# Expert stage: the up bias as a 97th row of the product, and one Gelu for three blocks of up outputs

## The chip, the cores and the metric

One core of a Trainium2 chip. The metric is the time of the program on the device in microseconds (us), the median of several runs. Lower is better. The kernel takes 2218.14 us before the change (three runs, 2217.45 to 2220.81).

## The reference

A batch of 64 images and texts goes through an image tokenizer and a text tower, to 57 tokens of width 192 for each sample; then come attention and a mixture of experts. Only the last part matters here:

```python
xf = x.reshape(-1, 192)                            # 3648 tokens, after a layer norm
router_logits = einsum('th,eh->te', xf, Wr)        # 8 experts
topk_vals, topk_idx = top_k(router_logits, 2)
routing_weights = softmax(topk_vals)
h = einsum('th,efh->etf', xf, Wi) + bi[:, None, :] # up, F = 768, with the bias bi
h = gelu(h, approximate=False)
expert_out = einsum('etf,ehf->eth', h, Wo) + bo[:, None, :]   # down
out = sum over the token's two experts of routing_weight * expert_out
```

Everything is in 32-bit floats.

## The kernel before

`build_program` runs the stages one after the other: image, text, attention, routing and experts. The routing stage copies the row of each token into the regions of its two experts in `dispatch_dram`, and makes a table of **64 slots** (`SLOTS`). A slot is 128 rows of one expert; an expert has as many slots as its tokens need, one after the other, and slots that are left over stand at the end. The table holds, for each slot, the first row, the expert, and `changed`, which says whether the slot has another expert than the slot two before it.

`expert_stage` works through these slots. All weight buffers are double, by the parity of the slot. Each engine has its own program, with 8 slots written out ahead of, inside and behind a loop; they meet at semaphores alone.

- **SyncE (SP)** issues all loads, in the order that `load(s, i)` gives: up weights of slot s+1, down weights of slot s, the 128 rows of x of slot s+4. `load_up` (from L1988) first reads expert and `changed` from the table (L1984, L1985), then waits until the up product of slot s-2 is done (`up_done`, L1991; s is here the slot that is loaded) and until its Gelus are (`hidden_ready`, L1993); both free the buffers `up_w` and `up_b` of this parity. Each wait is followed by an increment of a semaphore that nobody waits for. It then issues `up_w` (L1995: 96 partitions, 6144 B in each) and `up_b` (L1998: 128 partitions, 24 B in each), with `cond=changed`: when the expert stays, no data is moved, and the semaphore `up_loaded` counts all the same. `load_down` (L2001) waits for `bias_added` and issues the down weights (L2006: 128 partitions, 5376 B in each); `load_rows` (L1976) issues the rows of x (L1981: 128 partitions, 776 B in each).
- **TensorE** runs, per slot, `up` (L2055), `turn` of the next slot (L2044) and `down_of` the slot before (L2068). `up` waits for `up_loaded` and for `xT_ready`, then, for each of six blocks of 128 outputs, multiplies two halves (`h`) of 96 input features into PSUM (L2063), three blocks to a bank; the trace shows each of these 12 products as two matmuls. `down_of` does six products of 128 x 192 (L2074), again two matmuls each.
- **ScalarE (ACT)** takes the six blocks with one Gelu each (L2110), adds `up_b` as a bias per partition, and increments `hidden_ready` each time.
- **VectorE (DVE)** copies the turned rows to `xT` (L2122), adds the down bias and multiplies by the routing weight (`weigh`, L2125 to L2137).
- **GpSimd (POOL)** adds the results to the output with an indirect DMA (L2037) on a queue of its own.

Of the kernel before, what the change touches and what calls it, by code (L numbers as in the profile page):

```python
# [11 lines left out]
ACT = mybir.ActivationFunctionType  # L12
# [4 lines left out]
HALF = D // 2  # L17
# [1596 lines left out]
EXPERTS = 8  # L1614
F = 768
ROUTE_TILES = 4
ROW = D + 2
SLOT = 128
# [295 lines left out]
def expert_stage(nc, io, slots, wait_carrier):  # L1914

    FB = F // 128
# [3 lines left out]
    HB = FB // 2  # L1920

    with ExitStack() as ctx:
        def sb(name, shape, dt=F32):
            return ctx.enter_context(nc.sbuf_tensor("moe_sb_" + name, shape, dt))
# [4 lines left out]
        def sem(name):  # L1929
            return ctx.enter_context(nc.semaphore("moe_" + name))  # L1930

        ident = sb("ident", [128, 128])
        up_w = sb("up_w", [HALF, 2, 2, F])
        up_b = sb("up_b", [128, 2, FB])
        down = sb("down", [128, 2, (FB + 1) * D])
        x = sb("x", [SLOT, AHEAD, ROW])
        xT = sb("xT", [HALF, 2, 2, SLOT])
        hidden = sb("hidden", [128, 2, FB, SLOT])
        biased = sb("biased", [SLOT, 2, D])
        result = sb("result", [SLOT, 2, D])  # L1940
        turned_ps = ps("turned_ps", [HALF, 2, 512])
        up_ps = ps("up_ps", [128, 4, 512])
        down_ps = ps("down_ps", [SLOT, 2, 512])

        ident_loaded = sem("ident_loaded")
        rows_loaded = [sem("rows_loaded_%d" % i) for i in range(AHEAD)]
        up_loaded = [sem("up_loaded_even"), sem("up_loaded_odd")]
        down_loaded = [sem("down_loaded_even"), sem("down_loaded_odd")]
# [2 lines left out]
        up_done = sem("up_done")  # L1951
# [14 lines left out]
        def use_of_pair(i, k):  # L1966

            return k * (AHEAD // 2) + (i // 2 + 1)
# [3 lines left out]
        @block.sync  # L1972
        def _(sp):
            sp.dma_start(ident[:], io["ident"]).then_inc(ident_loaded, 16)

            def load_rows(s, i):  # L1976
                row = sp.value_load(slots[0:1, 0, bass.ds(s, 1)], min_val=0, max_val=SPARE)  # L1977
                if reached(s, AHEAD):
                    sp.wait_ge(added, (s - (AHEAD - 1)) * 16)
                    sp.sem_inc(wait_carrier, 1)  # L1980
                sp.dma_start(x[:, i, :], io["dispatch"][bass.ds(row, SLOT), :]).then_inc(rows_loaded[i], 16)  # L1981

            def weights_of(s):
                expert = sp.value_load(slots[0:1, 1, bass.ds(s, 1)], min_val=0, max_val=EXPERTS - 1)  # L1984
                changed = sp.value_load(slots[0:1, 2, bass.ds(s, 1)], min_val=0, max_val=1)  # L1985
                return bass.ds(expert, 1), changed

            def load_up(s, par):  # L1988
                expert, changed = weights_of(s)
                if reached(s, 2):  # L1990
                    sp.wait_ge(up_done, (s - 1) * 2)  # L1991
                    sp.sem_inc(wait_carrier, 1)
                    sp.wait_ge(hidden_ready, (s - 1) * FB)  # L1993
                    sp.sem_inc(wait_carrier, 1)
                sp.dma_start(up_w[:, par].rearrange("p h f -> p (h f)"),  # L1995
                             io["up_w"][expert].rearrange("e p f -> p (e f)"), cond=changed
                             ).then_inc(up_loaded[par], 16)
                sp.dma_start(up_b[:, par], io["up_b"][expert].rearrange("e p f -> p (e f)"), cond=changed  # L1998
                             ).then_inc(up_loaded[par], 16)

            def load_down(s, par):  # L2001
                expert, changed = weights_of(s)
                if reached(s, 2):
                    sp.wait_ge(bias_added, s - 1)
                    sp.sem_inc(wait_carrier, 1)
                sp.dma_start(down[:, par], io["down_w"][expert].rearrange("e p f -> p (e f)"), cond=changed  # L2006
                             ).then_inc(down_loaded[par], 16)

            def load(s, i):

                if not (isinstance(s, int) and s + 1 >= SLOTS):
                    load_up(s + 1, (i + 1) % 2)
                load_down(s, i % 2)
                if not (isinstance(s, int) and s + LEAD >= SLOTS):
                    load_rows(s + LEAD, (i + LEAD) % AHEAD)

            load_rows(0, 0)
            load_up(0, 0)
            for s in range(1, LEAD):
                load_rows(s, s)  # L2020
            for i in range(AHEAD):
                load(i, i)
            with sp.Fori(1, ROUNDS - 1) as k:
                for i in range(AHEAD):
                    load(k * AHEAD + i, i)
            for i in range(AHEAD):
                load(SLOTS - AHEAD + i, i)
# [16 lines left out]
        def _(pe):  # L2044
            def turn(s, i, k):

                pe.wait_ge(rows_loaded[i], (k + 1) * 16)
                if reached(s, 2):
                    pe.wait_ge(xT_ready, s - 1)
                for h in range(2):  # L2050
                    last = pe.transpose(turned_ps[:, i % 2, h * SLOT:(h + 1) * SLOT],  # L2051
                                        x[:, i, h * HALF:(h + 1) * HALF], ident[:])
                last.then_inc(turned, 1)

            def up(s, i, k):  # L2055
                pe.wait_ge(up_loaded[i % 2], use_of_pair(i, k) * 32)
                pe.wait_ge(xT_ready, s + 1)
                for b in range(2):
                    if reached(s, 2):
                        pe.wait_ge(hidden_ready, (s - 2) * FB + (b + 1) * HB)  # L2060
                    for m in range(b * HB, (b + 1) * HB):
                        for h in range(2):
                            mm = pe.matmul(up_ps[:, (i % 2) * 2 + b, (m - b * HB) * SLOT:(m - b * HB + 1) * SLOT],  # L2063
                                           up_w[:, i % 2, h, m * 128:(m + 1) * 128], xT[:, i % 2, h, :],
                                           start=(h == 0), stop=(h == 1))
                    mm.then_inc(up_done, 1)

            def down_of(s, i, k):  # L2068
                pe.wait_ge(down_loaded[i % 2], use_of_pair(i, k) * 16)
                pe.wait_ge(hidden_ready, (s + 1) * FB)  # L2070
                if reached(s, 2):
                    pe.wait_ge(bias_added, s - 1)
                for m in range(FB):
                    mm = pe.matmul(down_ps[:, i % 2, 0:D], hidden[:, i % 2, m, :],  # L2074
                                   down[:, i % 2, m * D:(m + 1) * D], start=(m == 0), stop=(m == FB - 1))
                mm.then_inc(down_done, 1)
# [11 lines left out]
                    down_of(s - 1, AHEAD - 1, k - 1)  # L2088

            pe.wait_ge(ident_loaded, 16)  # L2090
            turn(0, 0, 0)
            for i in range(AHEAD):
                step(i, i, 0)
# [7 lines left out]
        @block.scalar  # L2101
        def _(act):
            def gelu(s, i, k):
                act.wait_ge(up_loaded[i % 2], use_of_pair(i, k) * 32)
                if reached(s, 2):
                    act.wait_ge(down_done, s - 1)
                for m in range(FB):
                    if m % HB == 0:
                        act.wait_ge(up_done, s * 2 + (m // HB + 1))
                    act.activation(hidden[:, i % 2, m, :],  # L2110
                                   up_ps[:, (i % 2) * 2 + m // HB, (m % HB) * SLOT:(m % HB + 1) * SLOT], ACT.Gelu,
                                   bias=up_b[:, i % 2, m:m + 1]).then_inc(hidden_ready, 1)

            over_slots(act, gelu)

        @block.vector
        def _(dve):
            def take_turned(s, i, k):
                dve.wait_ge(turned, s + 1)
                if reached(s, 2):  # L2120
                    dve.wait_ge(up_done, (s - 1) * 2)
                dve.tensor_copy(xT[:, i % 2], turned_ps[:, i % 2, 0:2 * SLOT].rearrange("p (h n) -> p h n", h=2)  # L2122
                                ).then_inc(xT_ready, 1)

            def weigh(s, i, k):  # L2125
# [14 lines left out]
            def step(s, i, k):  # L2140
# [6 lines left out]
                elif reached(s, 1):  # L2147
                    weigh(s - 1, AHEAD - 1, k - 1)

            take_turned(0, 0, 0)  # L2150
            for i in range(AHEAD):
                step(i, i, 0)
# [27 lines left out]
def _layouts(a):  # L2180
# [96 lines left out]
    out["img_scale3"] = np.tile(scale3, (2, 1))  # L2277

    out["router_w"] = a["L0_ffn_Wr"].reshape(EXPERTS, 2, HALF).transpose(2, 1, 0)
    out["up_w"] = a["L0_ffn_Wi"].reshape(EXPERTS, F, 2, HALF).transpose(0, 3, 2, 1).reshape(EXPERTS, HALF, 2 * F)  # L2280
    down_w = a["L0_ffn_Wo"].reshape(EXPERTS, D, F // P, P).transpose(0, 3, 2, 1).reshape(EXPERTS, P, -1)
    down_b = np.broadcast_to(a["L0_ffn_bo"][:, None, :], (EXPERTS, P, D))
    out["up_b"] = a["L0_ffn_bi"].reshape(EXPERTS, F // P, P).transpose(0, 2, 1)
    out["down_w"] = np.concatenate([down_w, down_b], 2)

    out["earlier"] = np.stack([np.triu(np.ones((PAIR, PAIR)), 1), np.ones((PAIR, PAIR))], 1).astype(np.float32)
# [25 lines left out]
```

## Time and profile before

| | |
|---|---|
| median of three runs | 2218.14 us |
| the profiled execution | 2219.94 us, its span 2217.8 us |
| TensorE busy in the span | 1923.1 us (87%), mean granted clock 0.927 |
| VectorE, ScalarE, GpSimd busy | 50%, 42%, 18% |
| expert stage | from 1826.8 us (its first load) to the end |
| loads of `up_w`, `down`, `x`, `up_b` | 64 issues each: 576.0, 672.0, 97.0 and 3.0 KB |

The span goes from the first to the last instruction of the profiled execution. Times in the rows further down are counted from its start. SPq is SyncE's own sequence of instructions, in which DMAs are issued; PEld is TensorE's weight load, which overlaps its matmuls (PE). In a row of the DMA view a share is that of all 16 DMA engines of the core in the stretch that was asked for.

### The profile page before, as it was taken

How to read it: one execution, taken by the hardware profiler on the slowest of the kernel's cores; microseconds unless marked ns; L12 is line 12 of the kernel's file. 1: busy time of each engine (PE TensorE's matmuls, PEld its weight loads, DVE VectorE, ACT ScalarE, POOL GpSimd, SP SyncE). 2: the span in 40 equal slices, each digit the busy share in tenths (PEclk: the TensorE clock that was granted, in tenths of full speed). 3: DMA queues.
4: the chain of work that ended last, by engine and by line, in shares of the span. 5: the costliest groups of instructions: out<-in, count | busy, mean ns of one | idle time of the engine just before them, and what ended most of it. 6: DMA issues, size and time to landing. Idle time of an engine off the chain costs nothing. (4 is left out here: it accounts for less than half of the span.)

```text
span 2217.8 us, 41566 instructions
## 1 busy us (share of the span) xinstructions
PE 1923.1 (87%) x14658; PEld 1487.6 (67%) x14658; DVE 1098.6 (50%) x2159; ACT 929.5 (42%) x1794; POOL 408.2 (18%) x405
## 2 busy tenths in 40 slices
PE   8999989659999994599999999999996619988888
PEld 4656555324454453378888888888886618888888
DVE  6999898056666665244444444444443421111111
ACT  2565555322222230546656655655651303323222
POOL 1000000040100000012121222222221661223223
PEclk9999999879999997789999999999998558989999
DMA  5687867420000001322222222222221224442432
GB/s 137 175 208 194 205 169 190 111 56 14 7 14 6 20 0 36 124 68 67 65 69 69 69 61 67 60 69 69 72 58 44 52 71 119 90 123 45 113 82 30
DMA packets 143009, 182.92 MB, mean 82 GB/s; under 512 B 15932, under 2 KB 114368, under 8 KB 140338
## 3 DMA queue, kind: packets, MB, share of 16 engines
q1 hardware_dynamic: 127766, 167.58, 28.0%
q0 software_dynamic: 15104, 13.58, 3.9%
q8 instruction: 75, 1.23, 0.2%
q14 instruction: 64, 0.52, 0.1%
HBM read 172.49 MB, written 63.08 MB: 106 GB/s over the span
## 5 line engine op out<-in xcount | busy, mean ns | idle before, releaser
L1608 DVE SCALAR_TENSOR_TENSOR img_sb_acc<-img_sb_y,img_sb_par,img_sb_acc 128x1152 f32<-128x1152 f32 x240 | 319.9, 1414 | 0.0
L2063 PE MATMUL moe_ps_up_ps<-moe_sb_xT,moe_sb_up_w 96*128 96x128 f32 x1536 | 200.6, 292 | 38.0 <-DMA moe_sb_up_b<-in_up_b 37.8
L2063 PEld LDWEIGHTS moe_ps_up_ps<-moe_sb_xT,moe_sb_up_w 96*128 96x128 f32 x1536 | 194.8, 206 | 44.2 <-issue 38.7
L2110 ACT ACTIVATE moe_sb_hidden<-moe_ps_up_ps,moe_sb_up_b 128x128 f32<-128x128 f32 x384 | 113.0, 365 | 252.3 <-PE moe_ps_up_ps L2063 252.3
L730 POOL TENSOR_TENSOR att_sb_v_rows<-att_sb_v_rows,att_sb_v_b 114x768 f32<-114x768 f32 x64 | 116.8, 1825 | 507.2 <-DMA att_sb_v_rows<-v_dram 507.2
L902 ACT ACTIVATE att_sb_big<-att_ps_ring_ps,att_sb_qk_b 128x228 f32<-128x228 f32 x256 | 168.4, 693 | 89.8 <-PE att_ps_ring_ps L781 89.6
L781 PE MATMUL att_ps_ring_ps<-att_sb_xnT_high,att_sb_qkv_w_high 128*128 128x228 f32 x768 | 193.3, 277 | 0.0
L781 PE MATMUL att_ps_ring_ps<-att_sb_xnT_high,att_sb_qkv_w_low 128*128 128x228 f32 x768 | 175.4, 310 | 17.8 <-ACT att_sb_big L902 7.4
L255 PE MATMUL txt_ps_ring_ps<-txt_sb_xnT,txt_sb_in_w 96*96 96x512 f32 x384 | 179.0, 613 | 11.2 <-DVE txt_sb_conv L383 9.0
L1356 PE MATMUL img_ps_ring<-img_sb_x,img_sb_w 45*64 45x288 f32 x1920 | 147.5, 462 | 13.3 <-ACT img_sb_tok L1540 7.1
L2037 POOL DMA_INDIRECT out_dram<-moe_sb_result,moe_sb_x x64 | 98.9, 1545 | 290.6 <-DVE moe_sb_result L2137 212.7
L781 PEld LDWEIGHTS att_ps_ring_ps<-att_sb_xnT_high,att_sb_qkv_w_high 128*128 128x128 f32 x768 | 149.3, 194 | 0.0
L255 PEld LDWEIGHTS txt_ps_ring_ps<-txt_sb_xnT,txt_sb_in_w 96*96 96x96 f32 x384 | 61.9, 167 | 124.9 <-issue 86.9
L781 PEld LDWEIGHTS att_ps_ring_ps<-att_sb_xnT_high,att_sb_qkv_w_low 128*128 128x128 f32 x768 | 118.6, 192 | 36.4 <-ACT att_sb_big L902 15.8
L2122 DVE COPY moe_sb_xT<-moe_ps_turned_ps 96x256 f32<-96x256 f32 x64 | 26.9, 421 | 228.9 <-PE moe_ps_turned_ps L2051 228.9
L2074 PE MATMUL moe_ps_down_ps<-moe_sb_down,moe_sb_hidden 128*128 128x192 f32 x768 | 138.2, 331 | 2.1 <-DMA moe_sb_down<-in_down_w 2.0
L821 PE MATMUL att_ps_out_ps<-att_sb_probsT,att_sb_v_rows 114*128 114x114 f32 (+1 forms) x1024 | 130.3, 274 | 5.3 <-DVE att_sb_probsT L1013 5.3
L1356 PEld LDWEIGHTS img_ps_ring<-img_sb_x,img_sb_w 45*64 45x64 f32 x1920 | 87.7, 152 | 66.5 <-issue 22.6
L2074 PEld LDWEIGHTS moe_ps_down_ps<-moe_sb_down,moe_sb_hidden 128*128 128x128 f32 x768 | 126.4, 194 | 2.6 <-issue 2.6
L821 PEld LDWEIGHTS att_ps_out_ps<-att_sb_probsT,att_sb_v_rows 114*128 114x128 f32 (+1 forms) x1024 | 114.9, 164 | 18.4 <-DVE att_sb_probsT L1013 6.4
L905 ACT ACTIVATE att_sb_small<-att_ps_ring_ps,att_sb_qk_b 64x228 f32<-64x228 f32 x128 | 88.0, 687 | 92.5 <-PE att_ps_ring_ps L781 90.9
L267 PE MATMUL txt_ps_ring_ps<-txt_sb_ssm,txt_sb_dt_w 96*96 96x512 f32 x288 | 126.2, 593 | 0.0
(180 smaller groups left out, 3527.6 us busy)
## 6 DMA issues: line engine op xcount, KB each, us to landing
moe_sb_down<-in_down_w SPq DMA_DIRECT2D x64, 672.0 KB
moe_sb_up_w<-in_up_w SPq DMA_DIRECT2D x64, 576.0 KB
v_dram<-att_sb_v_tok SPq DMA_DIRECT2D x96, 228.0 KB
att_sb_v_rows<-v_dram SPq DMA_DIRECT2D x64, 342.0 KB
img_taps_dram<-img_sb_taps SPq DMA_DIRECT2D x40, 540.0 KB, 7.5
img_sb_cols<-img_taps_dram SPq DMA_DIRECT2D x40, 540.0 KB, 6.6
img_sb_x<-in_img_x SPq DMA_DIRECT2D x80, 236.2 KB, 4.4
img_sb_y_swapped<-img_sb_y SPq DMA_DIRECT2D x20, 341.7 KB, 9.0
```

The costliest lines, as they stand in the source:

```text
L255: mm = pe.matmul(ring_ps[:, (g * (IN + C) + k) % 4, :], in_w[:, h, k * HALF:(k + 1) * HALF], xnT[:, h, :], start=(h == 0), stop=(h == 1))
L267: mm = pe.matmul(ring_ps[:, (g_now * (IN + C) + IN + m) % 4, :], dt_w[:, c, m * HALF:(m + 1) * HALF], ssm[:, g % 2, c, :], start=(c == 0), ...
L730: pool.tensor_tensor(v_rows[:, j % 2], v_rows[:, j % 2], v_b[:], ALU.add).then_inc(v_ready, 1)
L781: mm = pe.matmul(slot[:, 0:GT], w[:, h, blk, :], x, start=(n == 0), stop=(n == 4))
L821: mm = pe.matmul(out_ps[0:(BIG, SMALL)[h], h, p * PAIR:(p + 1) * PAIR], v_rows[:, j % 2, p, features], probsT[:, p, :], start=True, stop=True)
L902: act.activation(wide[:, 2 * cp + third, :], slot, ACT.Identity, bias=qk_b[:, blk:blk + 1]).then_inc(ring_read, 1)
L1356: mm = pe.matmul(out[full_half(c), h, 0:2 * RPX], w0[64 * h:64 * h + IN_ROWS, dx, :], rows[:, :, dx:dx + REG], start=(dx == 0), stop=(dx = ...
L1608: done = dve.scalar_tensor_tensor(out, src, w, out, ALU.mult, ALU.add)
L2037: pool.indirect_dma_start(io["out"], bass.IndirectOffsetOnAxis(x[:, i, D:D + 1].bitcast(U32), 0), result[:, i % 2, :], None, compute_op=AL ...
L2063: mm = pe.matmul(up_ps[:, (i % 2) * 2 + b, (m - b * HB) * SLOT:(m - b * HB + 1) * SLOT], up_w[:, i % 2, h, m * 128:(m + 1) * 128], xT[:, i ...
L2074: mm = pe.matmul(down_ps[:, i % 2, 0:D], hidden[:, i % 2, m, :], down[:, i % 2, m * D:(m + 1) * D], start=(m == 0), stop=(m == FB - 1))
L2110: act.activation(hidden[:, i % 2, m, :], up_ps[:, (i % 2) * 2 + m // HB, (m % HB) * SLOT:(m % HB + 1) * SLOT], ACT.Gelu, bias=up_b[:, i % ...
```

## The change

The bias of the up product becomes a row of its weights. `up_w` gets 97 partitions: the 97th holds, for the first half (h = 0), the bias, and for the second zeros that nobody reads. `xT` gets 97 partitions as well; the 97th of the first half is set to 1.0 once, by VectorE, and TensorE waits for it (`ones_set`) ahead of its first turn. The product of the first half then runs over 97 rows, that of the second over 96. The buffer `up_b`, its transfer and SP's wait on `hidden_ready` go away. ScalarE takes the three blocks of a bank with one Gelu of 384 columns without a bias; `hidden_ready` counts 2 per slot rather than 6, `up_loaded` 16 rather than 32. On the host, the array that is loaded is laid out as 97 rows of 1536 values per expert.

```diff
-        up_w = sb("up_w", [HALF, 2, 2, F])
-        up_b = sb("up_b", [128, 2, FB])
+        up_w = sb("up_w", [HALF + 1, 2, 2, F])
...
-        xT = sb("xT", [HALF, 2, 2, SLOT])
+        xT = sb("xT", [HALF + 1, 2, 2, SLOT])
...
                 if reached(s, 2):
                     sp.wait_ge(up_done, (s - 1) * 2)
                     sp.sem_inc(wait_carrier, 1)
-                    sp.wait_ge(hidden_ready, (s - 1) * FB)
-                    sp.sem_inc(wait_carrier, 1)
                 sp.dma_start(up_w[:, par].rearrange("p h f -> p (h f)"),
                              io["up_w"][expert].rearrange("e p f -> p (e f)"), cond=changed
                              ).then_inc(up_loaded[par], 16)
-                sp.dma_start(up_b[:, par], io["up_b"][expert].rearrange("e p f -> p (e f)"), cond=changed
-                             ).then_inc(up_loaded[par], 16)
...
-                pe.wait_ge(up_loaded[i % 2], use_of_pair(i, k) * 32)
+                pe.wait_ge(up_loaded[i % 2], use_of_pair(i, k) * 16)
...
-                        pe.wait_ge(hidden_ready, (s - 2) * FB + (b + 1) * HB)
+                        pe.wait_ge(hidden_ready, (s - 2) * 2 + (b + 1))
...
+                            own = slice(0, HALF + 1 - h)
...
-                                           up_w[:, i % 2, h, m * 128:(m + 1) * 128], xT[:, i % 2, h, :],
+                                           up_w[own, i % 2, h, m * 128:(m + 1) * 128], xT[own, i % 2, h, :],
...
-                pe.wait_ge(hidden_ready, (s + 1) * FB)
+                pe.wait_ge(hidden_ready, (s + 1) * 2)
...
+            pe.wait_ge(ones_set, 1)
...
-                act.wait_ge(up_loaded[i % 2], use_of_pair(i, k) * 32)
                 if reached(s, 2):
                     act.wait_ge(down_done, s - 1)
-                for m in range(FB):
-                    if m % HB == 0:
-                        act.wait_ge(up_done, s * 2 + (m // HB + 1))
-                    act.activation(hidden[:, i % 2, m, :],
-                                   up_ps[:, (i % 2) * 2 + m // HB, (m % HB) * SLOT:(m % HB + 1) * SLOT], ACT.Gelu,
-                                   bias=up_b[:, i % 2, m:m + 1]).then_inc(hidden_ready, 1)
+                for b in range(2):
+                    act.wait_ge(up_done, s * 2 + (b + 1))
+                    act.activation(hidden[:, i % 2, b * HB:(b + 1) * HB, :].rearrange("p m n -> p (m n)"),
+                                   up_ps[:, (i % 2) * 2 + b, 0:HB * SLOT], ACT.Gelu).then_inc(hidden_ready, 1)
...
-                dve.tensor_copy(xT[:, i % 2], turned_ps[:, i % 2, 0:2 * SLOT].rearrange("p (h n) -> p h n", h=2)
+                dve.tensor_copy(xT[0:HALF, i % 2], turned_ps[:, i % 2, 0:2 * SLOT].rearrange("p (h n) -> p h n", h=2)
...
+            dve.memset(xT[HALF:HALF + 1, :, 0, :], 1.0).then_inc(ones_set, 1)
...
+    up_w = np.zeros((EXPERTS, HALF + 1, 2, F), f)
+    up_w[:, :HALF] = a["L0_ffn_Wi"].reshape(EXPERTS, F, 2, HALF).transpose(0, 3, 2, 1)
+    up_w[:, HALF, 0] = a["L0_ffn_bi"]
+    out["up_w"] = up_w.reshape(EXPERTS, HALF + 1, 2 * F)
```

## Rows read from the trace of the kernel before

**Rows 1.** The page, part 4: the chain that ended last, by engine.

```profile
SPq 7%; PE 5%; issue 4%; DMA 2%; DVE 0%; POOL 0%; POOLq 0%; DVEq 0%
```

**Rows 2.** Groups of the expert stage: busy us, mean ns; idle before, releasers.

```profile
L2063 PE MATMUL moe_ps_up_ps<-moe_sb_xT,moe_sb_up_w 96*128 96x128 f32 x1536 | 200.6, 292 | 38.0 <-DMA moe_sb_up_b<-in_up_b 37.8 <-issue 0.2
L2063 PEld LDWEIGHTS moe_ps_up_ps<-moe_sb_xT,moe_sb_up_w 96*128 96x128 f32 x1536 | 194.8, 206 | 44.2 <-issue 38.7 <-DMA moe_sb_up_b<-in_up_b 5.3
L2074 PEld LDWEIGHTS moe_ps_down_ps<-moe_sb_down,moe_sb_hidden 128*128 128x128 f32 x768 | 126.4, 194 | 2.6 <-issue 2.6
L2110 ACT ACTIVATE moe_sb_hidden<-moe_ps_up_ps,moe_sb_up_b 128x128 f32<-128x128 f32 x384 | 113.0, 365 | 252.3 <-PE moe_ps_up_ps L2063 252.3
```

**Rows 3.** Timeline, one steady slot: start us, length us, work, [idle before, releaser].

```profile
2161.44 2.84 PE L2063 MATMUL moe_ps_up_ps<-moe_sb_xT,moe_sb_up_w 96*128 96x128 f32 x24
2164.12 0.38 PE L2051 MATMUL moe_ps_turned_ps<-moe_sb_ident,moe_sb_x 128*96 128x128 f32 x2
2164.34 2.12 PE L2074 MATMUL moe_ps_down_ps<-moe_sb_down,moe_sb_hidden 128*128 128x192 f32 x12
2166.29 2.84 PE L2063 MATMUL moe_ps_up_ps<-moe_sb_xT,moe_sb_up_w 96*128 96x128 f32 x24
...
2201.79 0.88 ACT L2110 ACTIVATE moe_sb_hidden<-moe_ps_up_ps,moe_sb_up_b 128x128 f32<-128x128 f32 x3 [2.63 <-PE moe_ps_up_ps L2063]
```

**Rows 4.** Timeline of TensorE: the stage's start, one change of expert, the last slot.

```profile
1834.47 5.49 PE L2063 MATMUL moe_ps_up_ps<-moe_sb_xT,moe_sb_up_w 96*128 96x128 f32 x24 [3.89 <-DMA moe_sb_up_b<-in_up_b]
1840.99 5.49 PE L2063 MATMUL moe_ps_up_ps<-moe_sb_xT,moe_sb_up_w 96*128 96x128 f32 x24 [0.60 <-DMA moe_sb_up_b<-in_up_b]
...
1944.60 5.49 PE L2063 MATMUL moe_ps_up_ps<-moe_sb_xT,moe_sb_up_w 96*128 96x128 f32 x24 [4.11 <-DMA moe_sb_up_b<-in_up_b]
...
2200.25 2.84 PE L2063 MATMUL moe_ps_up_ps<-moe_sb_xT,moe_sb_up_w 96*128 96x128 f32 x24
```

**Rows 5.** Waits in the stage (us in total, times, longest), TensorE's, then SP's queue.

```profile
PE moe_ps_turned_ps L2051 <- DMA moe_sb_x<-dispatch_dram: 43.4, 1, 43.4
PE moe_ps_up_ps L2063 <- DMA moe_sb_up_b<-in_up_b: 37.8, 19, 4.7
SPq L1994 <- ACT moe_sb_hidden L2110: 2.4, 4, 0.9
```

**Rows 6.** Timeline of SP: first issue, a change of expert, and slots without one.

```profile
1829.71 0.34 SPq L1995 DMA_DIRECT2D moe_sb_up_w<-in_up_w  x1
...
1940.04 0.35 SPq L1995 DMA_DIRECT2D moe_sb_up_w<-in_up_w  x1
1940.68 0.34 SPq L1998 DMA_DIRECT2D moe_sb_up_b<-in_up_b  x1
...
2011.44 0.07 SPq L1995 DMA_DIRECT2D moe_sb_up_w<-in_up_w  x1
2011.81 0.07 SPq L1998 DMA_DIRECT2D moe_sb_up_b<-in_up_b  x1
...
2016.70 0.07 SPq L1995 DMA_DIRECT2D moe_sb_up_w<-in_up_w  x1
```

**Rows 7.** DMA view, 1825 to 2217 us: packets, MB, share of engines; KB, landing.

```profile
q1 hardware_dynamic: 15760, 26.93, 23.4%
q0 software_dynamic: 9216, 6.30, 15.0%
...
moe_sb_x<-dispatch_dram SPq DMA_DIRECT2D x64, 97.0 KB, 2.3
```

**Rows 8.** DMA view: 114 rows stored (1114.4 to 1116.8), 45 rows loaded (54.6 to 56.9).

```profile
DMA packets 121, 0.24 MB, mean 101 GB/s; under 512 B 6, under 2 KB 6, under 8 KB 120
q1 hardware_dynamic: 120, 0.23, 31.9%
...
DMA packets 78, 0.26 MB, mean 112 GB/s; under 512 B 30, under 2 KB 30, under 8 KB 78
```

**Rows 9.** DMA view, 416.2 to 417.8 us (image stage): packets, MB, share of engines.

```profile
q1 hardware_dynamic: 87, 0.66, 98.4%
```

More of the change, by code:

```diff
@@ L1945, in expert_stage @@
         ident_loaded = sem("ident_loaded")
+        ones_set = sem("ones_set")
         rows_loaded = [sem("rows_loaded_%d" % i) for i in range(AHEAD)]
@@ L2279, in _layouts @@
     out["router_w"] = a["L0_ffn_Wr"].reshape(EXPERTS, 2, HALF).transpose(2, 1, 0)
-    out["up_w"] = a["L0_ffn_Wi"].reshape(EXPERTS, F, 2, HALF).transpose(0, 3, 2, 1).reshape(EXPERTS, HALF, 2 * F)
+    up_w = np.zeros((EXPERTS, HALF + 1, 2, F), f)
+    up_w[:, :HALF] = a["L0_ffn_Wi"].reshape(EXPERTS, F, 2, HALF).transpose(0, 3, 2, 1)
+    up_w[:, HALF, 0] = a["L0_ffn_bi"]
+    out["up_w"] = up_w.reshape(EXPERTS, HALF + 1, 2 * F)
     down_w = a["L0_ffn_Wo"].reshape(EXPERTS, D, F // P, P).transpose(0, 3, 2, 1).reshape(EXPERTS, P, -1)
     down_b = np.broadcast_to(a["L0_ffn_bo"][:, None, :], (EXPERTS, P, D))
-    out["up_b"] = a["L0_ffn_bi"].reshape(EXPERTS, F // P, P).transpose(0, 2, 1)
     out["down_w"] = np.concatenate([down_w, down_b], 2)
```

## The prediction

> **What bounds the kernel now.** I read the chain of waits first. It names SyncE's queue (SPq) before TensorE, and all its lines lie in the expert stage [rows 1]. So I then read only that stage, the stretch from 1825 us to the end. By groups [rows 2], the up product (L2063) takes 200.6 us; ACT's Gelu takes 113.0 us and idles 252.3 us waiting for the up product, so ACT is never late. Slot by slot [rows 3], TensorE repeats up, turn, down with a period of 2166.29 - 2161.44 = 4.85 us, of which the up product is 2164.12 - 2161.44 = 2.68. 64 slots at that pace are 310 us. The stage takes more because TensorE waits at L2063 for the transfer of the bias, 37.8 us in 19 waits, and restarts at the lower clock [rows 4, 5].
>
> There are two reasons for these waits. SP works through its own list of instructions, and a slot in which it loads nothing costs it 2016.70 - 2011.44 = 5.26 us [rows 6], more than TensorE's 4.85. And at a change of expert the weights of two slots in a row come new, each after the slot two before it has released the buffer.
>
> **How many DMA engines share a load.** This decides the change, so I worked it out from the counts. In the stage SP's queue (q1) carries 15760 packets [rows 7]. A row of a tile is one packet: 16 loads of up_w with 96 rows, 16 of up_b and 16 of down with 128 rows, 64 of x with 128 rows and the identity with 128 make 13952. The bytes agree that there are 16 loads of each weight: 8 experts, two buffers. The other 1808 are 113 transfers x 16: each transfer ends with one short packet per engine that took part, and 96 and 128 rows went over 16 engines. A store of 114 rows in the attention stage shows 120 packets, 6 of them short, so 114 rows go over 6 engines; in the image stage two loads of 45 rows leave 30 short packets, 15 each [rows 8]. 16, 6 and 15 are in each case the largest number up to 16 that divides the rows. The change makes up_w 97 rows. 97 is prime, so by this pattern **all 97 rows go through one engine**.
>
> By the Trainium skill, DMA: Bandwidth & Descriptors, section "Why a DMA increments its semaphore by 16 and not by 1", a copy takes the largest count up to 16 that divides the slowest dimension of both sides, and 127 partitions go to one engine; the three counts of this trace agree, but no row here has a prime count. It speaks against this change by itself; the sums below rest on the rows alone.
>
> **Part by part.**
> *up_w with 97 rows.* Price of one packet of 6144 B on one engine: the fast bound is a quiet stretch of the image stage, 0.66 MB in 1.6 us at 98.4% of 16 engines, 26.2 GB/s each, or 0.234 us [rows 9]. The slow bound is the expert stage as a whole: 26.93 MB in 23.4% of 16 x 392 us is 18.3 GB/s, or 0.335 us, with 16 engines contending [rows 7]. A lone engine contends with little, so it is nearer to the first: I take 0.24 us, 23.3 us for one load. Now a load is 6 packets for each engine, and takes 4.6 us from issue to use (1940.04 to 1944.60 [rows 4, 6]).
>
> At a change of expert at slot c, let T be the end of the up product of slot c-2. SP then issues load c, and load c+1 one slot later; this one stands behind the first on the same engine. So up(c+1) can start only at T plus: issue and first packet 1.3 (0.3 for SP; the first packet I put at 1.0 us after it, as a whole load of x has landed 2.3 us after its issue [rows 7]); 2 x 97 x 0.24 = 46.6; the share of one load of x rows on that engine, 8 packets, 0.4; and the shares of three output additions. The additions' queue (q0) holds 15.0% of 16 x 392 us, 0.92 us on each engine for one of 64 [rows 7], so 2.8. The sum is 51.1 us. At full pace the same stretch takes 3 x 4.85 - 2.68 = 11.9. The weights of the down product stand behind in the same queue with 8 packets each, 2 us; the up product of 2.7 to 5.5 us ahead of them covers that. If it did not, it would cost up to 2 us more at each change.
>
> *Clock.* After a wait of 4.11 us an up product took 5.49 us, against 2.84 at full speed; after the 43.4 us of idle time ahead of the stage two in a row took 5.49 [rows 3 to 5]. The granted clock is then at its lower level, 1.2 rather than 2.4 GHz. So a restart costs between 5.49 - 2.84 = 2.65 us and twice that and about 1.2 for the turns and the down product between and behind them, 6.5 us. I take 4 for each change, between them, as the new waits of 16 to 19 us lie between that of 4 us and the 43 us of idle time ahead of the stage. W, from T to the start of up(c+1) with this loss, is 55.1 us. For the first expert, counted from the first issue at 1829.71, it is 1.0 + 46.6 + 1.2 (three loads of x) + 4 = 52.8.
>
> *up_b and the wait on hidden_ready gone from SP.* One skipped transfer of up_b costs SP 2011.81 - 2011.44 = 0.37 us, a real one 0.64 [rows 6]: 50 x 0.37 + 14 x 0.64 = 27 us of SP's time, and SP falls to 4.85 a slot or a little less. The wait itself was 2.4 us in all [rows 5]. With one engine loading, SP stands at its wait on up_done during each load and is ahead afterwards, so the rest of the slots run at TensorE's pace. That gain is in the sum.
>
> *97th row in the product.* Weight load of 96 rows 206 ns mean, of 128 rows 194 [rows 2]: the number of rows isn't priced, 0. Bounds: 0 below, as a 97th row takes nothing away; above, TensorE's whole slot paced by the slower of the two groups, also 0 within the noise. The one memset and the wait on ones_set end within the 3.9 us that TensorE waits for its first weights [rows 4]; exposed, they would be one short DVE operation, under 0.5 us once.
>
> *Gelu.* Three of 128 columns take 0.88 us; one of 384 takes between 0.365 (one now) and 0.88 [rows 2, 3]. Two per slot are at most 1.8 us of 4.85, covered by the turn and the next up product. PE's wait for the buffer then counts to 2 rather than 6 and falls on the same event. 0, or 0.5 us less at the very end, where the last down product waits for the last Gelu.
>
> *Sum.* An expert with n slots takes W from T to up(c+1), then n-3 periods and one up product to the next T. With 8 experts and 64 slots, from the first issue: 1829.7 + sum of W + (64 - 24) x 4.85 + 8 x 2.68 + 4.85 (the last expert goes on to slot 63) + 14.8 (from the end of the last up product, 2203.0, to the end) = 2064.8 + sum of W. The profile of before fits with W = 19.1, a plain 11.9 with 7.2 of waits and slow clock. After: 52.8 + 7 x 55.1 = 438.5, and a span of 2503.3. The profiled execution is 2219.94 for a span of 2217.8, 2.1 more; it is 1.8 above the median of the runs. So I predict **2504 us**, 13% slower.
>
> **Rivals.**
> *A. The load is spread over 16 engines all the same* (one takes 7 rows). For it: no prime count stands in the trace. Against: 114 rows could have gone 8 to an engine over 15, and went over 6. Then only SP's relief is left. It gives back at least 27 us of SP's time, and at most the 38 to 43 us that TensorE waits at L2063 with its issue part [rows 2, 5], as SP's list is what sets the end. About 30: **2188 us**, faster. It decides if one load of 97 rows lands within the 7 us from the release of a buffer to its use (2 x 4.85 - 2.68).
> *B. One engine, but at the slow price*, as every packet waits for HBM: 0.095 x 194 x 8 = 147 us more, **2651 us**. For it: the stage's own mean. Against: that mean comes from crowded stretches.
> *C. The load doesn't matter as it is hidden*: one engine, and the time stays. It would need 46.6 us within the 11.9 that a pair of loads has. The waits at L2063 are already there with loads of 4.6 us, so I give it next to nothing: **2218 us**.
>
> **How the numbers follow.** The forecast (one engine, 2475 to 2590) gets 0.66, B 0.20, A 0.10, C 0.01, and 0.03 is left for a slower engine than B's. What 0.2% is, about 4.4 us, is what a measurement of this kernel can tell from no change. Faster 0.10, same 0.01, slower 0.89. Low end: 0.234 a packet and a restart of 2.65 at each change, 2504 - 9 - 11, and 9 less where fewer additions interleave: 2475. High end: B with a restart of 6.5, 2651 + 20 = 2671; I take 2675. A is left out.
>
> **What would show it.** Right: in the stage q1 has 16 x 97 packets of 6144 B with 16 short ones in all for them, one for each load and not 16; the DMA share in a load is near 1/16 of all engines, some 26 GB/s; TensorE waits twice at a change for up_w, near 19 us and then near 16; 4.85 us a slot stays; Gelu groups of 128 x 384 x128. Wrong: loads that land in 4 us (A), packets over 0.3 us (B), slots longer than 4.85 with the weights there (a cost of the 97th row), or a down product that waits for its weights longer than 2 us.

## The result, and the profile after

The changed kernel takes **2504.17 us** (median of four runs, 2504.12 to 2507.58) against 2217.8 us for the kernel before (now the median of four runs): ratio 1.129, 95% interval 1.126 to 1.131. The profiled execution has a span of 2502.2 us; the prediction's sum had given 2503.3.

The page of the changed kernel, part 4, the chain of waits by engine and the head of the list by line. It answers to [rows 1]:

```profile
DMA 14%; PE 6%; SPq 5%; issue 2%; DVE 0%; POOL 0%; POOLq 0%; DVEq 0%
DMA moe_sb_up_w<-in_up_w 14%; PE moe_ps_up_ps L2060 4%; PE moe_ps_down_ps L2071 2%; SPq L1981 1%; SPq L1984 1%; SPq L1985 1%; SPq L1977 1%; DMA out_dram<-moe_sb_result,moe_sb_x 0%; SPq L1993 0%; SPq L2002 0%; PE moe_ps_turned_ps L2047 0%; DVE moe_sb_biased L2126 0%; POOL out_dram L2033 0%; SPq L1991 0%; SPq L1979 0%
```

In place of SP's queue the load of up_w is now the largest part of the chain, with 14% of the span, 350 us. The groups of the expert stage, as in [rows 2] (the up product is L2060 now, the Gelu L2106):

```profile
L2060 PE MATMUL moe_ps_up_ps<-moe_sb_xT,moe_sb_up_w 97*128 97x128 f32 x768 | 172.8, 311 | 308.2 <-DMA moe_sb_up_w<-in_up_w 308.2
L2060 PE MATMUL moe_ps_up_ps<-moe_sb_xT,moe_sb_up_w 96*128 96x128 f32 x768 | 169.3, 306 | 0.0
L2071 PE MATMUL moe_ps_down_ps<-moe_sb_down,moe_sb_hidden 128*128 128x192 f32 x768 | 135.7, 327 | 0.0
L2106 ACT ACTIVATE moe_sb_hidden<-moe_ps_up_ps 128x384 f32<-128x384 f32 x128 | 62.9, 491 | 596.9 <-PE moe_ps_up_ps L2060 596.9
L2145 DVE MEMSET moe_sb_xT<- 1x256 f32 x1 | 0.3, 272 | 31.8 <-PEq L1635 31.8
```

TensorE now waits 308.2 us for up_w, where it waited 37.8 us for the bias. Its 16 waits are the 16 loads, two for each of 8 experts. The products over 97 and over 96 rows have means of 311 and 306 ns. In a steady slot all 24 together take 2.84 us and the slot 4.85 us, as before the change, so no cost of the 97th row in the product is seen. The DMA view of the stage, 1825 to 2501 us, answers to [rows 7]:

```profile
DMA packets 22464, 33.45 MB, mean 49 GB/s; under 512 B 2337, under 2 KB 18850, under 8 KB 22450
q1 hardware_dynamic: 13232, 26.97, 12.0%
```

16 x 97 packets of up_w, 16 x 128 of down, 64 x 128 of x and 128 of the identity make 11920. The other 1312 are short ones: 81 x 16 for the identity, the x and the down loads, and 16, **one for each load of up_w**. A stretch of 6 us in the middle of a load, 1946 to 1952 us, in which little else moves:

```profile
DMA packets 29, 0.15 MB, mean 25 GB/s; under 512 B 1, under 2 KB 5, under 8 KB 29
q1 hardware_dynamic: 24, 0.15, 5.9%
q0 software_dynamic: 5, 0.00, 0.4%
```

24 packets in 5.9% of the 16 engines' 6 us are 0.236 us each. One engine is 6.25% of 16, so these packets and the few of the additions (q0) take about the time of one engine. With what comes between them a packet passes every 0.25 us. The change of expert at slot 7 on TensorE's timeline, with SP's issues after it:

```profile
1900.91 2.84 PE L2060 MATMUL moe_ps_up_ps<-moe_sb_xT,moe_sb_up_w 97*128 97x128 f32 x24
1903.59 0.38 PE L2047 MATMUL moe_ps_turned_ps<-moe_sb_ident,moe_sb_x 128*96 128x128 f32 x2
...
1930.34 5.07 PE L2060 MATMUL moe_ps_up_ps<-moe_sb_xT,moe_sb_up_w 97*128 97x128 f32 x24 [19.57 <-DMA moe_sb_up_w<-in_up_w]
...
1955.84 5.48 PE L2060 MATMUL moe_ps_up_ps<-moe_sb_xT,moe_sb_up_w 97*128 97x128 f32 x24 [18.27 <-DMA moe_sb_up_w<-in_up_w]
1961.12 0.63 PE L2047 MATMUL moe_ps_turned_ps<-moe_sb_ident,moe_sb_x 128*96 128x128 f32 x2
1961.54 2.40 PE L2071 MATMUL moe_ps_down_ps<-moe_sb_down,moe_sb_hidden 128*128 128x192 f32 x12
1963.78 2.84 PE L2060 MATMUL moe_ps_up_ps<-moe_sb_xT,moe_sb_up_w 97*128 97x128 f32 x24
```

```profile
1904.59 0.29 SPq L1993 DMA_DIRECT2D moe_sb_up_w<-in_up_w  x1
...
1912.62 0.65 SPq L1993 DMA_DIRECT2D moe_sb_up_w<-in_up_w  x1
1914.97 19.06 SPq L2002 DMA_DIRECT2D moe_sb_down<-in_down_w  x1
```

T, the end of the up product of slot 5, is 1903.59. up(8) starts at 1955.84, 52.25 us later (the sum said 51.1), and the next one 7.94 rather than 4.85 us after it, 3.1 us lost to the slow clock (the sum said 4). Together that is 55.3 us, where the sum had W = 55.1. The granted clock around it (the number behind POOL's busy time; then DMA share and GB/s):

```profile
1938.00:1955.00 17.00, 0.00 (x0) 0.00 (x0) 0.35 (x2) 0.00 (x0) 1.54 (x1) 0.61 0.25 73
1956.00:1962.00 6.00, 6.00 (x28) 5.98 (x29) 0.12 (x1) 0.98 (x2) 0.00 (x0) 0.50 0.03 13
1963.80:1982.00 18.20, 18.20 (x146) 18.20 (x146) 4.39 (x12) 3.93 (x8) 6.17 (x4) 1.00 0.24 38
```

The clock falls to its lower level (0.50, 1.2 GHz) in the wait and is back at 1.00 (2.4 GHz) some 8 us after TensorE resumes.

### The profile page after: what moved, and what is told of

It is laid out like the page before. It is cut to its first block and busy times, and to the rows that moved or that the text cites. A ratio compares the mean times of both kernels' runs of the same rounds, so it can differ in the third digit from the quotient of the medians.

```text
span 2502.2 us, 40906 instructions
## 1 busy us (share of the span) xinstructions
PE 1943.7 (78%) x14658; PEld 1512.7 (60%) x14658; DVE 1099.6 (44%) x2160; ACT 880.9 (35%) x1538; POOL 407.6 (16%) x405
## 5 line engine op out<-in xcount | busy, mean ns | idle before, releaser
L2060 PE MATMUL moe_ps_up_ps<-moe_sb_xT,moe_sb_up_w 97*128 97x128 f32 (+1 forms) x1536 | 220.1, 309 | 308.2 <-DMA moe_sb_up_w<-in_up_w 308.2
L2060 PEld LDWEIGHTS moe_ps_up_ps<-moe_sb_xT,moe_sb_up_w 97*128 97x128 f32 (+1 forms) x1536 | 214.9, 223 | 312.9 <-issue 249.3
L2106 ACT ACTIVATE moe_sb_hidden<-moe_ps_up_ps 128x384 f32<-128x384 f32 x128 | 62.9, 491 | 596.9 <-PE moe_ps_up_ps L2060 596.9
L2071 PE MATMUL moe_ps_down_ps<-moe_sb_down,moe_sb_hidden 128*128 128x192 f32 x768 | 135.7, 327 | 0.0
L821 PEld LDWEIGHTS att_ps_out_ps<-att_sb_probsT,att_sb_v_rows 114*128 114x128 f32 (+1 forms) x1024 | 115.7, 165 | 18.3 <-DVE att_sb_probsT L1013 6.1
L2071 PEld LDWEIGHTS moe_ps_down_ps<-moe_sb_down,moe_sb_hidden 128*128 128x128 f32 x768 | 124.3, 191 | 0.1
```

The costliest lines, as they stand in the source:

```text
L821: mm = pe.matmul(out_ps[0:(BIG, SMALL)[h], h, p * PAIR:(p + 1) * PAIR], v_rows[:, j % 2, p, features], probsT[:, p, :], start=True, stop=True)
```

## The experiments

All ratios are to the kernel before on the same chip. Its median was 2221.33 us on the chip of the runs with 112, 98 and 106 rows and of only97, 2219.24 us on that of split97, gelu6, sp_kept and lean, and 2225.61 us on that of 102 rows and of only97_lean and after_lean; so a difference of a few us between runs of different groups shows nothing. UP_ROWS stands for HALF + 1 in the buffer and in the array in memory; the product always reads 97 rows of it, so the padding is zeros that nobody uses.

**Other row counts.** Four kernels that differ from the changed one in one number:

```diff
-        up_w = sb("up_w", [HALF + 1, 2, 2, F])
+        up_w = sb("up_w", [UP_ROWS, 2, 2, F])      # 112, 98, 106 or 102
...
-    up_w = np.zeros((EXPERTS, HALF + 1, 2, F), f)
+    up_w = np.zeros((EXPERTS, UP_ROWS, 2, F), f)
```

> The changed kernel with up_w padded to 112 rows in memory and in the buffer; the product still reads 97, so the result is the same and only zeros are loaded besides. Theory (the number of rows sets how many DMA engines share the load): 112 = 16 x 7, so 16 engines with 7 packets each, 16 short packets per load, landing in some 5 us; what is left is SP's relief: 2188 us, between 2170 and 2205, faster than before. Rival (the product over 97 rows, the Gelu of 384 columns or the missing wait on hidden_ready costs the time): those are all still in, so it stays near 2500.

> up_w padded to 98 rows, nothing else changed against the changed kernel. Theory (largest number up to 16 that divides the rows): 98 = 14 x 7, so 14 engines with 7 packets each; within 5 us of the run with 112 rows, near 2190. Rival (any row count that is no multiple of 16 falls to one engine): 2504 and a bit.

> up_w padded to 106 rows. Theory: 106 = 2 x 53, so 2 engines with 53 packets each. Of the changed kernel's 2504 this takes away 2 x (97 - 53) packets of 0.254 us at each of 8 experts, 179 us: about 2325, though it moves 9% more bytes. Rival (one engine for all that is no multiple of 16): 106 packets in a row, 2504 + 37 = 2541. Rival (the bytes or the number of rows matter): slightly over 2504.

> up_w padded to 102 rows, nothing else changed against the changed kernel. Theory (largest number up to 16 that divides the rows): 102 = 6 x 17, so 6 engines with 17 packets each, 6 short packets per load; 17 x 0.26 = 4.4 us for one load and 8.8 for two, against 7 us of slack for each: up to 5 us at a change over the run with 98 rows, 2180 to 2220. Rival (only powers of two and 14 or 15 of them are used, so 2 engines): near 2340.

| rows | engines | short packets of 16 loads | waits for up_w, us | time, us |
|---|---|---|---|---|
| 97 | 1 | 16 | 308.2 | 2504.17 |
| 106 | 2 | 32 | 149.0 | 2346.62 (one run) |
| 102 | 6 | 96 | 30.4 | 2199.5 (two runs) |
| 98 | 14 | 224 | 11.3 | 2181.5 (one run) |
| 112 | 16 | 256 | 10.7 | 2174.89 |

The engines are counted as above, by taking the rows of all tiles and 81 x 16 from the packets of q1 in the stage, for 112, 106, 102 and 98 rows:

```profile
q1 hardware_dynamic: 13712, 28.45, 12.7%
```

```profile
q1 hardware_dynamic: 13392, 27.86, 11.9%
```

```profile
q1 hardware_dynamic: 13392, 27.47, 12.5%
```

```profile
q1 hardware_dynamic: 13456, 27.07, 11.9%
```

For 112: 13712 - 1792 - 10368 - 1296 = 256. The time falls as the engines grow in number, and not with the bytes: 98 rows take 323 us less than 97, and 112 rows, the most bytes of all, are the fastest (whether 14 and 16 engines differ can't be told from one run with 98 rows). 112 rows against the kernel before: ratio 0.979, interval 0.977 to 0.982. The rival of rows98 and rows106 (one engine for all but multiples of 16) falls, and with it that of rows102 (2 engines), that of rows106 (the bytes matter) and that of rows112 (product, Gelu or missing wait). 106 rows came out 22 us over the expectation, which took the 88 saved packets of a change at 0.254 us each, 22.4 us, and left the pace of the other 106 as it was on one engine. By the packet records of the two traces a packet of up_w took 0.264 us on average with 106 rows and 0.248 with 97. So 194 x 0.248 - 106 x 0.264 = 20.1 us are saved at a change: that explains some 18 of the 22 us. Why these packets were slower was not measured.

**The transfer alone.** The kernel before, with 97 rows loaded and 96 used:

```diff
-        up_w = sb("up_w", [HALF, 2, 2, F])
+        up_w = sb("up_w", [HALF + 1, 2, 2, F])
...
-                                           up_w[:, i % 2, h, m * 128:(m + 1) * 128], xT[:, i % 2, h, :],
+                                           up_w[0:HALF, i % 2, h, m * 128:(m + 1) * 128], xT[:, i % 2, h, :],
```

> The kernel before with one thing changed: up_w has 97 rows in memory and in the buffer, the 97th zero and never read; bias transfer, waits, product over 96 rows and six Gelus per slot are those of before. Theory: the transfer alone makes the loss, 2504 to 2515 us, with SP's longer list hidden in its waits. Rival (the product, the Gelu or the waits make the loss): 2218.

Measured 2535.65 us (one run). The transfer alone makes the whole loss; but the run is 21 us above the top of what I expected. On its page SP's queue has 7% of the chain, as in the kernel before, and its timeline shows, in an expert of 13 slots, waits that the changed kernel no longer has, and then the change of expert (lines of the up product alone):

```profile
DMA 12%; SPq 7%; PE 5%; issue 3%; ACT 0%; DVE 0%; POOL 0%; POOLq 0%; DVEq 0%
```

```profile
2215.31 2.84 PE L2063 MATMUL moe_ps_up_ps<-moe_sb_xT,moe_sb_up_w 96*128 96x128 f32 x24
2221.21 2.94 PE L2063 MATMUL moe_ps_up_ps<-moe_sb_xT,moe_sb_up_w 96*128 96x128 f32 x24 [0.89 <-DMA moe_sb_up_b<-in_up_b]
2227.20 2.94 PE L2063 MATMUL moe_ps_up_ps<-moe_sb_xT,moe_sb_up_w 96*128 96x128 f32 x24 [0.88 <-DMA moe_sb_up_b<-in_up_b]
2232.51 2.94 PE L2063 MATMUL moe_ps_up_ps<-moe_sb_xT,moe_sb_up_w 96*128 96x128 f32 x24 [0.20 <-DMA moe_sb_up_b<-in_up_b]
2237.77 2.94 PE L2063 MATMUL moe_ps_up_ps<-moe_sb_xT,moe_sb_up_w 96*128 96x128 f32 x24
...
2268.75 5.28 PE L2063 MATMUL moe_ps_up_ps<-moe_sb_xT,moe_sb_up_w 96*128 96x128 f32 x24 [25.87 <-DMA moe_sb_up_b<-in_up_b]
```

Slots follow at 5.3 to 6.0 us there rather than at 4.85. The larger part lies at the change: up(37) starts 31.0 us after up(36), in the changed kernel 25.6 us (2224.38 to 2249.95), as SP is behind and issues the load late. At four of the seven changes behind the first expert it is 4.4 to 5.4 us. To tell SP's list from the bias packets, both this kernel and the changed one got a shorter list: the two values from the table are read once for a slot.

```diff
-            def load_down(s, par):
-                expert, changed = weights_of(s)
+            def load_down(s, par, read):        # load_up likewise
+                expert, changed = read
...
+                own = held.pop("next", None)
                 if not (isinstance(s, int) and s + 1 >= SLOTS):
-                    load_up(s + 1, (i + 1) % 2)
-                load_down(s, i % 2)
+                    up = weights_of(s + 1)
+                    load_up(s + 1, (i + 1) % 2, up)
+                    if i + 1 < AHEAD:
+                        held["next"] = up
+                load_down(s, i % 2, own if own is not None else weights_of(s))
```

> The run only97 (the kernel before with 97 rows loaded), and SP reads a slot's expert and flag once rather than twice in 7 of 8 slots, 1.15 us off its list. It asks why only97 took 31 us more than the changed kernel. Theory (SP's list: 5.23 us a slot against TensorE's 4.85, and the jump of its loop, use up SP's lead within experts of 10 and 13 slots, so the missing relief of 0.5 us a slot shows in spite of the long loads): 2495 to 2512. Rival (the 2048 small packets of the bias, or the landing of up_b behind up_w, make the 31 us): stays within 2525 to 2536.

> The changed kernel with the same shorter list of SP. Theory (with up_b gone SP's 4.74 us a slot are within TensorE's 4.85, and TensorE waits for nothing but the 16 loads): 2494 to 2505, at most 8 us less for an issue that comes up to 1 us earlier at each of 8 changes. Rival (SP still holds TensorE up between the changes): 2480 or less.

With it only97 falls to 2510.38 us (two runs), 25 us less, with the bias packets all there: the 31 us between only97 and the changed kernel were mostly SP's list. The changed kernel gains nothing from it: 2503.5 and 2512.63 us, up to 8 us over what was expected, on a chip where the kernel before is slower as well (2225.6 us), ratio 1.127 against 1.129, though SP's queue falls from 5% to 2% of its chain. TensorE's only waits at the up product, before and after this edit, are the 16 loads.

```profile
DMA 14%; PE 10%; SPq 2%; issue 1%; DVE 0%; POOL 0%; POOLq 0%; DVEq 0%
```

**The 97th row on its own.** 

```diff
-                sp.dma_start(up_w[:, par].rearrange("p h f -> p (h f)"),
-                             io["up_w"][expert].rearrange("e p f -> p (e f)"), cond=changed
-                             ).then_inc(up_loaded[par], 16)
+                for own in (slice(0, HALF), slice(HALF, HALF + 1)):
+                    sp.dma_start(up_w[own, par].rearrange("p h f -> p (h f)"),
+                                 io["up_w"][expert, own].rearrange("e p f -> p (e f)"), cond=changed
+                                 ).then_inc(up_loaded[par], 16)
...
-                pe.wait_ge(up_loaded[i % 2], use_of_pair(i, k) * 16)
+                pe.wait_ge(up_loaded[i % 2], use_of_pair(i, k) * 32)
```

> The changed kernel with the load of up_w issued as two transfers, 96 rows and then the 97th alone, each only when the expert changes. Theory (one transfer of 97 rows falls to one engine; SP's list sets the rest): the 96 rows go over 16 engines again, 17 short packets per pair of transfers, and only SP's second issue comes on top of the run with 112 rows: 50 x 0.37 + 14 x 0.64 = 27 us at most, so between 2175 and 2202. Rival (the 97th row needs a slow path whatever it travels with): 2400 and more.

2194.57 us, ratio 0.989 (0.987 to 0.991). The same 97 rows and the same bytes, divided into 96 and 1, take 310 us less than in one transfer. q1 has 13488 packets in the stage, which leaves 272 short ones for these loads, 17 for each pair of transfers, as expected. The time lies 20 us above the run with 112 rows, within the 27 us that the second issue was expected to take at most; TensorE's waits for up_w are 23.7 us there against 10.7. How much of the 20 us is the issue was not measured apart.

**Where the gain of 112 rows lies.** Once with six Gelus per slot again, once with SP's old list (the wait on hidden_ready, and up_b transferred but not used):

```diff
-                    act.activation(hidden[:, i % 2, b * HB:(b + 1) * HB, :].rearrange("p m n -> p (m n)"),
-                                   up_ps[:, (i % 2) * 2 + b, 0:HB * SLOT], ACT.Gelu).then_inc(hidden_ready, 1)
+                    for m in range(HB):
+                        last = act.activation(hidden[:, i % 2, b * HB + m, :],
+                                              up_ps[:, (i % 2) * 2 + b, m * SLOT:(m + 1) * SLOT], ACT.Gelu)
+                    last.then_inc(hidden_ready, 1)
```

> The run with 112 rows, but six Gelus of 128 columns per slot rather than two of 384. Theory (ScalarE is never late): 2175, within 4 us of the run with 112 rows. Rival (the single Gelu frees buffers and hidden blocks earlier and makes part of the gain): 2185 or more.

```diff
+                    sp.wait_ge(hidden_ready, (s - 1) * 2)
+                    sp.sem_inc(wait_carrier, 1)
...
+                sp.dma_start(up_b[:, par], io["up_b"][expert].rearrange("e p f -> p (e f)"), cond=changed
+                             ).then_inc(up_loaded[par], 16)
...
-                pe.wait_ge(up_loaded[i % 2], use_of_pair(i, k) * 16)
+                pe.wait_ge(up_loaded[i % 2], use_of_pair(i, k) * 32)
```

> The run with 112 rows, but SP keeps its old list: the wait on hidden_ready and its increment, and the transfer of up_b, which is loaded and not used. Theory (the gain of the run with 112 rows is SP's shorter list): back to 2210 to 2225, with SP again first in the chain. Rival (the gain comes from the Gelu or the product): stays at 2175 to 2180.

Six Gelus: 2173.06 us, ratio 0.979 (0.977 to 0.981), the same as two. SP's old list: 2215.58 us, ratio 0.998 (0.997 to 0.999), so nearly all of the gain goes with the wait and the transfer that SP no longer has. TensorE's waits, first with 112 rows, then with SP's old list:

```profile
PE moe_ps_up_ps L2061 <- DMA moe_sb_up_w<-in_up_w: 10.7, 10, 4.6
```

```profile
PE moe_ps_up_ps L2066 <- DMA moe_sb_up_b<-in_up_b: 36.9, 16, 5.1
```

TensorE waits for the bias as well in sp_kept, so its packets could be the cause rather than SP's list. The timelines of SP and TensorE at the same change of expert tell the two apart, first with 112 rows, then with SP's old list (SP's lines of up_w and one of the up product):

```profile
2010.25 0.07 SPq L1994 DMA_DIRECT2D moe_sb_up_w<-in_up_w  x1
2015.02 0.07 SPq L1994 DMA_DIRECT2D moe_sb_up_w<-in_up_w  x1
2019.77 0.34 SPq L1994 DMA_DIRECT2D moe_sb_up_w<-in_up_w  x1
...
2024.32 2.94 PE L2061 MATMUL moe_ps_up_ps<-moe_sb_xT,moe_sb_up_w 97*128 97x128 f32 x24 [0.71 <-DMA moe_sb_up_w<-in_up_w]
```

```profile
2028.93 0.07 SPq L1997 DMA_DIRECT2D moe_sb_up_w<-in_up_w  x1
2034.13 0.07 SPq L1997 DMA_DIRECT2D moe_sb_up_w<-in_up_w  x1
2039.65 0.36 SPq L1997 DMA_DIRECT2D moe_sb_up_w<-in_up_w  x1
...
2044.27 5.45 PE L2066 MATMUL moe_ps_up_ps<-moe_sb_xT,moe_sb_up_w 97*128 97x128 f32 x24 [4.39 <-DMA moe_sb_up_b<-in_up_b]
```

From SP's issue of up_w to the product that waits for it there are 4.55 us without the bias and 4.62 with it, so the bias packets add next to nothing. At the other changes where TensorE waits for the first load it is 5.1 and 5.2 us without and 4.9 to 5.3 with the bias. What differs is SP's round in a slot without a load: 4.77 us without, 5.20 with, against TensorE's 4.85. SP falls behind, and the load is issued late.

**The faster version.** 112 rows and the shorter list of SP:

> The run with 112 rows, and SP reads a slot's expert and flag from the table once rather than twice: load_down takes the values that load_up has read for the same slot, except at the first slot of each eight. That takes 1.15 us from SP's list in 7 of 8 slots. Theory (in the run with 112 rows TensorE's own pace is the bound and SP is late only behind the loop's jump and at changes of expert; TensorE waits there 16 us for up_w in all, some 5 of them for the first load): 4 to 10 us less than the run with 112 rows, 2165 to 2171. Rival (SP's list is still the bound everywhere): 55 x 1.0 = 50 us less, 2125. Rival (registers held over more instructions cost something): 2175 or more.

2166.87 us, ratio **0.975** (0.973 to 0.977), against 0.979 (0.977 to 0.982) for the run with 112 rows. SP's queue has 0% of the chain, SP itself now waits 79.0 us for VectorE, as it is ahead, and of the 5.8 us that TensorE waits for up_w (L2066) 4.7 are the first load:

```profile
PE 12%; DMA 2%; issue 0%; SPq 0%; DVE 0%; POOL 0%; POOLq 0%; DVEq 0%
```

```profile
SPq L2002 <- DVE moe_sb_biased L2132: 79.0, 56, 4.6
```

## Why the prediction came out as it did

*One engine for 97 rows.* Shown: 16 short packets in the changed kernel, and counts of 2, 6, 14 and 16 engines for 106, 102, 98 and 112 rows, each the largest number up to 16 that divides the rows. What the prediction had inferred from 96, 128, 114 and 45 rows holds for a prime count too. By the Trainium skill, DMA: Bandwidth & Descriptors, section "Why a DMA increments its semaphore by 16 and not by 1", a copy takes the largest count up to 16 that divides the slowest dimension of both sides; the five counts here agree.

*0.24 us a packet.* Measured 0.236 us in the quiet middle of a load and, by the trace's records of all 1552 packets of up_w, 0.248 us on average. That is close to the quiet end of the bounds, 0.234 [rows 9], and far from the crowded one, 0.335. The crowded bound was a fair one: the packets of up_w in the kernel before took 0.348 us on average. From T to the start of up(c+1) the seven changes took 52.3 to 53.3 us, 52.7 on average, 1.6 us more than the sum. 194 packets at 0.008 us more are 1.6 of it, so the other terms, issue, additions and loads of x, were right together. TensorE's two waits at a change were 19.6 to 21.0 and 16.4 to 18.3 us, where the prediction had 19 and 16.

*Clock.* This term was too large. The loss was 3.1 us at the change shown above, but 1.8 to 3.1 and 2.4 on average at all seven, where the sum had 4 and bounds of 2.65 and 6.5. The lower bound counted a whole up product at the lower clock. But the product behind the second wait took 5.49 us at one change only, and 4.68 to 5.48 at the others. The shortest of them, behind waits as long as at the rest:

```profile
2322.62 5.18 PE L2060 MATMUL moe_ps_up_ps<-moe_sb_xT,moe_sb_up_w 97*128 97x128 f32 x24 [20.86 <-DMA moe_sb_up_w<-in_up_w]
...
2347.56 4.68 PE L2060 MATMUL moe_ps_up_ps<-moe_sb_xT,moe_sb_up_w 97*128 97x128 f32 x24 [17.59 <-DMA moe_sb_up_w<-in_up_w]
...
2354.25 2.84 PE L2060 MATMUL moe_ps_up_ps<-moe_sb_xT,moe_sb_up_w 97*128 97x128 f32 x24
```

*How near the total is* is luck in part. 1.6 us too little for the transfers and 1.6 too much for the clock cancel at each change: W was 55.1 on average, as predicted. The first expert took 51.5 us rather than 52.8, from a first issue 0.3 us later, and that leaves the 1.1 us by which the span misses the sum. Each error alone would have moved the total by some 11 us.

*SP's list.* The prediction said that with up_b gone SP no longer sets the pace between the changes. That holds for the changed kernel: its slots keep to 4.85 us, and a shorter list gives nothing. The reason given with it, that one engine's long loads leave SP ahead, is not enough by itself: only97 has these long loads and SP's old list, and takes 31 us more. An SP list of 5.2 us a slot and the jump of its loop use up a lead of some 7 us well within an expert of 10 or 13 slots. So the relief was needed, and the transfer alone costs some 315 us, of which SP's relief gave back about 30.

*Rival A's price.* It said 2188 us for a load spread over 16 engines, and 43 us as the most that could be gained; 112 rows gave 46 us. The mis-sized term is the waits at L2063: it counted the idle time alone. The stage from 1875 us, within slot 7 in both kernels, to some 5 us after the start of the last up product, before the change and then with 112 rows (TensorE's busy time is the number behind the length, the granted clock the third from the end):

```profile
1875.00:2205.00 330.00, 294.39 (x2152) 288.54 (x2152) 61.53 (x168) 100.59 (x342) 87.99 (x57) 0.95 0.39 86
```

```profile
1875.00:2160.00 285.00, 278.38 (x2156) 275.03 (x2155) 61.67 (x169) 55.99 (x114) 88.00 (x57) 1.00 0.46 103
```

Of the 45 us between them, 29 are idle time of TensorE (35.6 against 6.6) and 16 are busy time: practically the same matmuls run faster, as the clock no longer falls after waits. Rival A had left these 16 us out.

*Gelu, 97th row, memset.* They cost nothing that shows, as predicted: gelu6 is even with rows112, a steady slot still takes 4.85 us, and the memset, 0.27 us from 1827.18, ends before the first weights are there.

*The wait of SP within an issue* was not in the prediction, which had SP stand at its wait on up_done during each load. During the first load of a change SP stands in the issue of the down weights instead, 19.06 us at the change shown. This cost nothing that shows here: TensorE never waits for the down weights (0.0 us at L2071), and its waits for up_w are those that the packets make.

## What to carry to other kernels

Before adding a row to a loaded tile, look at the row count's divisors: from 96 to 97 rows a load went from 16 DMA engines to 1 and from 4.6 to 25 us, and padding to 112 rows, with 15% more bytes, brought it back. To see how many engines a transfer uses, count the short packets it leaves. And where a queue's own list of instructions is the bound, a transfer or a wait less per round can be worth more than its bytes say: here one transfer and one wait less are 0.4 to 0.5 us a slot of SP's time, and 40 us in all.

## What the runs showed of the hardware beside that

SP's issue of a transfer, 0.3 us otherwise, took **19.06 us** at 1914.97 while one engine had two loads of 97 packets before it. With two loads of 53 packets ahead on two engines (106 rows) the same issue took 4.50 us, with 112 rows 0.33. This fits a queue of limited length on one engine that holds up the issue of a transfer which is mostly for the 15 idle ones; no row shows the queue itself. The load of x behind it was issued at 1934.86, 27 us after the one before (1907.62). In a kernel with less slack this could be a second loss.

A Gelu with a bias per partition takes longer than one without. Those of 128 columns took 365 ns each on average with a bias [rows 2] and 277 without, in the run gelu6; one of 384 columns takes 491 without. Three with a bias, one after another, are busy for 0.88 us [rows 3].

```profile
L2108 ACT ACTIVATE moe_sb_hidden<-moe_ps_up_ps 128x128 f32<-128x128 f32 x384 | 78.7, 277 | 248.3 <-PE moe_ps_up_ps L2061 248.3
```
